# Layer jobs instead of stages: relation table and projection done half a block of nodes at a time inside the two graph layers

## What was changed

Both stages become jobs inside the layers. A job takes half a block, 64 nodes; there are 98, one starts every four groups from group 32 on, and its steps (phases) are spread over the groups that follow, each on its engine, behind that engine's work for the group. Job s takes the nodes at `order[s]`. In the first layer a job leaves its rows of `xt_next`, the nodes' new values in `nodes_a`, and zeros in `nodes_b`; in the second it leaves `xl`, `q` and `kv` in HBM (keys beside values). The scores load all keys from `kv` into SBUF at their start, and TensorE waits for them. In the combining stage the loads of the last of eight parts are issued by SyncE (three of five a set) and ScalarE (two), instead of by SyncE alone.

```diff
+HALF = P // 2
+JOBS = 2 * W
+JOB = 2 * SLOTS * SLOTS
+JOB_REACH = 4 * SLOTS
 class Spot(Group):
+    def job(self, phase):
+        return (self.q - phase) % SLOTS == 0 and self.within(-phase, JOB, JOB + JOBS * SLOTS)
+    def job_at(self, phase):
+        return self.turn(-phase) - JOB // SLOTS
...
+class Layer:
+    def make_index(self, act, x):
+        if x.edge():
+            act.wait_ge(self.s_freed, x.at() + 1)
+            self.nc.scalar.activation(self.index[x.slot()][:, :], self.t["row"][:, bass.ds(x.at() * G, G)], ACT.Copy)\
+                .then_inc(self.s_index, 1)
+    # gather, sum_messages, make_hot, make_block_hot, add_sums: as in aggregate
+    def half_block(self, kind, s, size=HALF):
+        return offsets(self.nc, kind, self.t["order"], s, 1, W * P - size)[0]
...
+def first_layer(nc, m, t, d, x_in, w_all, self_w, bias):
+    SELF, SUM, RELU, KEEP, TABLE, OUT = 0, 1, 2, 3, 3, 6
...
+    # scalar, body of group x
+            a.make_index(act, x)
+            if x.edge(-SLOTS):
+                act.wait_ge(s_met, x.at(-SLOTS) + 1)
+                nc.scalar.activation(t["counts"][...], ps_met[...], ACT.Copy).then_inc(s_counted, 1)
+            if x.job(RELU):
+                s = x.job_at(RELU)
+                act.wait_ge(s_sum, s + 1)
+                if not x.first_job(RELU):
+                    act.wait_ge(s_x, s * 2)
+                    act.wait_ge(s_keep, s)
+                nc.scalar.activation(xts[:, :], summed[:, :], ACT.Relu, bias=bcol[:, :]).then_inc(s_xts, 1)
+            if x.job(OUT):
+                s = x.job_at(OUT)
+                if not x.first_job(OUT):
+                    act.wait_ge(s_st, s * 16)
+                for half in range(2):
+                    act.wait_ge(s_x, s * 2 + (half + 1))
+                    nc.scalar.activation(xo[:, half * COLS:(half + 1) * COLS], ps_x[half][0:HALF, :], ACT.Copy)\
+                        .then_inc(s_out, 1)
...
+    # tensor, behind the group's sums and counts
+            if x.job(SELF):
+                nc.tensor.matmul(ps_self[:, 0:HALF], wself[:, :], t["nodes_a"][:, bass.ds(o, HALF)],
+                                 start=True, stop=True).then_inc(s_self, 1)
+            if x.job(TABLE):
+                for half in range(2):
+                    nc.tensor.matmul(ps_x[half][0:HALF, :], xts[:, :], wrel[:, half * COLS:(half + 1) * COLS],
+                                     start=True, stop=True).then_inc(s_x, 1)
...
+    # vector, behind add_sums
+            if x.job(SUM):
+                v.wait_ge(s_self, s + 1)
+                nc.vector.tensor_tensor(summed[:, :], ps_self[:, 0:HALF], t["nodes_b"][:, bass.ds(o, HALF)], ALU.add)\
+                    .then_inc(s_sum, 1)
+            if x.job(KEEP):
+                nc.vector.tensor_copy(t["nodes_b"][:, bass.ds(o, HALF)], zero_rows[:, 0:HALF]).then_inc(s_zero, 1)
+                v.wait_ge(s_xts, s + 1)
+                nc.vector.tensor_copy(t["nodes_a"][:, bass.ds(o, HALF)], xts[:, :]).then_inc(s_keep, 1)
...
+def second_layer(nc, m, t, d, self_w, bias, wq, wk, wv, bq, bk, bv, g1, be1):
+    SELF, SUM, RELU, ROWS, RES, STD1, NORM1, STD2, NORM2, TURN, SCALE, QKV, OUT = range(13)
...
+    # scalar, body of group x, behind make_index(act, x)
+            if x.job(RELU):    # waits s_sum (VectorE, SUM), s_rows
+                nc.scalar.activation(ht[:, :], summed[:, :], ACT.Relu, bias=bcol[:, :]).then_inc(s_ht, 1)
+            if x.job(STD1):    # waits s_var (VectorE, RES)
+                nc.scalar.activation(moments[0][:, 1:2], moments[0][:, 1:2], ACT.Sqrt, bias=eps[0:HALF, :])\
+                    .then_inc(s_std, 1)
+            if x.job(STD2):    # waits s_var (VectorE, NORM1)
+                nc.scalar.activation(moments[1][:, 1:2], moments[1][:, 1:2], ACT.Sqrt, bias=eps[0:HALF, :])\
+                    .then_inc(s_std, 1)
+            if x.job(SCALE):   # waits s_nt (TensorE, TURN), s_qkv of the job before
+                nc.scalar.activation(n1t[:, :], ps_n[:, 0:HALF], ACT.Identity, scale=gain[:, :], bias=offset[:, :])\
+                    .then_inc(s_n1t, 1)
+            if x.job(OUT):     # waits s_qkv (TensorE, QKV), s_sq of the job before
+                nc.scalar.activation(qkv[:, :], ps_qkv[0:HALF, 0:3 * D], ACT.Copy).then_inc(s_out, 1)
...
 def score(nc, m, t, d, curv, wc, bc):
+        sp.dma_start(t["nodes_k"][:, 0:W * P].rearrange("p (a e) -> p a e", e=D),
+                     d["kv"][:, 0:D].rearrange("(a p) e -> p a e", p=P)).then_inc(s_keys, 16)
...
+        pe.wait_ge(s_keys, 16)
...
 def combine(nc, m, t, d):
+    turns, SHARE = GP // SLOTS, 3
+    def last_part(engine, kind, lo, hi):
...
+                for j in range(lo, hi):
+                    engine.dma_start(rows[q][:, j, :], d["slots"][bass.ds(r[j - lo], P), :]).then_inc(s_rows[q], 16)
...
-        with sp.Fori(0, PARTS) as a:
+        with sp.Fori(0, PARTS - 1) as a:
...
+        last_part(sp, mybir.EngineType.SP, 0, SHARE)
...
+        last_part(act, mybir.EngineType.Activation, SHARE, SET)
```

More of the change, by code:

```diff
@@ L46 @@
 ELSEWHERE = 65536.0
+HALF = P // 2
+JOBS = 2 * W
+JOB = 2 * SLOTS * SLOTS
+JOB_REACH = 4 * SLOTS
+assert all((2 * w * SLOTS + JOB) * G * W >= (w + 1) * K for w in range(W))
 assert GROUPS % PARTS == 0 and GP % SLOTS == 0 and TP + W - 1 <= PAIRS
@@ L435, in batch_rows @@
     return table[bass.ds(x.at(k) * (BT * P), BT * P), :].rearrange("(a p) e -> p a e", p=P)
[L438 to L545, removed]
@@ L548, in batch_of @@
-def batch_of(nodes, x, k=0):
-    return nodes[:, bass.ds(x.at(k) * (BT * P), BT * P)]
 class Group:
@@ L618, in fixed, with first_job @@
         return isinstance(self.i, int)
+    def job(self, phase):
+        return (self.q - phase) % SLOTS == 0 and self.within(-phase, JOB, JOB + JOBS * SLOTS)
+    def job_at(self, phase):
+        return self.turn(-phase) - JOB // SLOTS
+    def first_job(self, phase):
+        return self.near == JOB + phase and self.fixed()
 def walk_edges(engine, body, marks, reach, lead):
@@ L638, in walk_edges @@
         body(Spot(e // SLOTS, e % SLOTS, e))
[L641 to L689, removed]
-            if first and x.live(-SLOTS):
-                act.wait_ge(s_met, x.at(-SLOTS) + 1)
-                nc.scalar.activation(t["counts"][:, bass.ds(x.at(-SLOTS), 1)], ps_met[x.slot(-SLOTS, 2)][0:W, 0:1],
-                                     ACT.Copy).then_inc(s_counted, 1)
-        walk(act, group, 0, SLOTS if first else 0)
-        if first:
-            act.wait_ge(s_counted, GROUPS)
-    @block.gpsimd
-    def _(pool):
@@ new lines, with __init__, gather @@
+class Layer:
+    def __init__(self, nc, m, t, d, xt):
+        self.nc, self.t, self.d = nc, t, d
+        self.xt = xt.rearrange("n (r e) -> (n r) e", r=R)
+        self.index = [m.sb(f"index{q}", [P, G], I32) for q in range(SLOTS)]
+        self.msg = [m.sb(f"msg{q}", [P, G, D]) for q in range(SLOTS)]
+        self.hot = [m.sb(f"hot{h}", [P, G, P]) for h in range(2)]
+        self.block_hot = [m.sb(f"block_hot{h}", [P, G, W], BF16) for h in range(2)]
+        self.ps = [m.ps(f"ps_agg{h}", [D, G, P]) for h in range(2)]
+        self.s_index, self.s_hot, self.s_freed, self.s_acc, self.s_read, self.passed, self.s_block_hot = (
+            m.sem(n) for n in ("a_index", "a_hot", "a_msg_free", "a_added", "a_ps_read", "a_passed", "a_block_hot"))
+        self.s_msg = t["landed"]
+        self.at = add_landed(t, [TURNS * G * 16] * SLOTS)
+    def make_index(self, act, x):
[3 more added lines that the diff above has]
+                .then_inc(self.s_index, 1)
+    def gather(self, pool):
@@ L704, in _ @@
                 g = i * SLOTS + q
-                ring_index(pool, s_index, g + 1, passed)
+                ring_index(pool, self.s_index, g + 1, self.passed)
                 for j in range(G):
-                    pool.indirect_dma_start(msg[q][:, j, :], None, xt,
-                                            bass.IndirectOffsetOnAxis(ap=index[q][:, j:j + 1], axis=0))\
-                        .then_inc(s_msg[q], 16)
+                    pool.indirect_dma_start(self.msg[q][:, j, :], None, self.xt,
+                                            bass.IndirectOffsetOnAxis(ap=self.index[q][:, j:j + 1], axis=0))\
+                        .then_inc(self.s_msg[q], 16)
@@ new lines, in sum_messages, with make_hot @@
+    def sum_messages(self, pe, x):
+        q, h = x.slot(), x.slot(0, 2)
+        pe.wait_ge(self.s_hot, x.at() + 1)
+        pe.wait_ge(self.s_read, x.at() + 1)
+        pe.wait_ge(self.s_msg[q], x.turn() * (16 * G) + (16 * G + self.at[q]))
+        for j in range(G):
+            last = self.nc.tensor.matmul(self.ps[h][:, j, :], self.msg[q][:, j, :], self.hot[h][:, j, :],
+                                         start=True, stop=True)
+        last.then_inc(self.s_freed, 1)
+    def make_hot(self, v, x):
+        self.nc.vector.tensor_tensor(
+            self.hot[x.slot(1, 2)][:, :, :], self.t["iota16"][:, :].unsqueeze(1).to_broadcast([P, G, P]),
```

(269 more changed lines are left out.)

391 lines of the change are left out of this document (236 added, 155 removed).

## The computation

```
# N = 6250 nodes, E = 206250 edges sorted by dst, width 128, 8 relations
def rgcn(x, W, SW, b):                       # a layer, run twice
    xt  = einsum('nd,rde->rne', x, W)        # relation table, 8 rows a node
    agg = segment_sum(xt[rel, src], dst)     # gather by edge, sum by target
    return relu(agg + x @ SW + b)

h  = rgcn(rgcn(x, w1, sl1, b1), w2, sl2, b2)
x  = layernorm(x + h)
n  = layernorm(x) * g1 + be1
q, k, v = n @ Wq + bq, n @ Wk + bk, n @ Wv + bv
s  = sum_over_head(q[src] * k[tgt]) / 4 + (curv @ Wc + bc)    # 8 heads
p  = softmax of s over the edges of one target
x  = x + segment_add(p * v[tgt], to=src) @ Wo + bo
x  = layernorm(x_before + x + ffn(layernorm(x) * g2 + be2))
```

## Baseline

| | |
|---|---|
| median of three runs | 9680.16 us |
| profiled execution, its own time | 9682.77 us |
| span of its profile | 9681.0 us |
| busy: PE, PEld, DVE, ACT, POOL | 6258.6, 5261.1, 5897.8, 2293.3, 6565.0 us |
| layer one, last addition of VectorE (line 812) starts | 2260.55 us |
| layer two, first instruction of VectorE (line 773) starts | 2383.76 us |
| layer two, last instruction of VectorE (line 824) starts | 4563.40 us |
| projection, last instruction of VectorE (line 1064) starts | 4805.11 us |

### Profiler output for the unedited kernel

How to read it: one execution, slowest core, us unless ns; L and a number is a source line. 1 busy time by engine, 2 the same in 40 slices (tenths; PEclk the granted TensorE clock), 3 DMA queues, 4 the chain that set the end, 5 groups by cost and what they waited for, 6 DMA issues and landing times. The chain is left out here.

```text
span 9681.0 us, 165158 instructions
## 1 busy us (share of the span) xinstructions
PE 6258.6 (65%) x29073; PEld 5261.1 (54%) x29074; DVE 5897.8 (61%) x17342; ACT 2293.3 (24%) x6178; POOL 6565.0 (68%) x6719
## 2 busy tenths in 40 slices
PE   6444444446666666666488888888545666666666
PEld 3444444443545455454287888888435556555654
DVE  4444444444555555555588888888845666667655
ACT  3000000001000000000155555555323333333301
POOL 4777777773777777776077777777467777777710
PEclk7555555557555555555655555555556887778758
DMA  6222222223111121111255555555235666656631
GB/s 177 52 52 52 52 52 52 52 52 139 50 51 50 50 50 50 50 50 49 71 137 136 136 137 137 137 136 136 75 87 132 151 151 149 149 147 153 150 88 31
DMA packets 1021255, 922.76 MB, mean 95 GB/s; under 512 B 207753, under 2 KB 899059, under 8 KB 1021095
## 3 DMA queue, kind: packets, MB, share of 16 engines
q0 software_dynamic: 214496, 443.25, 16.8%
q1 hardware_dynamic: 631951, 345.55, 13.8%
q10 hardware_dynamic: 174720, 133.02, 6.8%
HBM read 732.25 MB, written 191.65 MB: 95 GB/s over the span
## 5 line engine op out<-in xcount | busy, mean ns | idle before, releaser
L729 PE MATMUL stage_ps_agg<-stage_hot,stage_msg 128*128 128x128 f32 x6656 | 1714.7, 439 | 1850.3 <-DMA stage_msg<-xt,stage_index 1130.3
L729 PEld LDWEIGHTS stage_ps_agg<-stage_hot,stage_msg 128*128 128x128 f32 x6656 | 1481.8, 328 | 1980.9 <-DVE stage_hot L794 635.6
L1160 POOL DMA_INDIRECT big<-q,stage_index x1664 | 1594.3, 958 | 755.8 <-issue 445.6
L707 POOL DMA_INDIRECT stage_msg<-xt_next,stage_index x1664 | 1663.5, 1000 | 638.8 <-issue 571.2
L812 DVE TENSOR_TENSOR big<-big,stage_ps_agg 128x128 f32 x3328 | 955.3, 287 | 1873.0 <-PE stage_ps_agg L729 1515.9
L1547 POOL DMA_INDIRECT slots<-big,stage_index x1664 | 1667.7, 1002 | 529.3 <-issue 448.1
L707 POOL DMA_INDIRECT stage_msg<-xt,stage_index x1664 | 1587.4, 954 | 569.0 <-issue 474.2
L688 ACT ACTIVATE stage_index<-big 128x4 int32 (+1 forms) x832 | 170.2, 205 | 3998.3 <-PE stage_ps_agg L729 3978.7
L1601 PE MATMUL stage_ps_sums<-stage_hot,big 128*128 128x128 f32 x4160 | 789.8, 358 | 191.1 <-DVE big L1719 185.0
L1591 PE MATMUL stage_ps_val<-nodes_a,big 128*128 x3328 | 663.5, 361 | 359.4 <-ACT big L1506 338.7
L1601 PEld LDWEIGHTS stage_ps_sums<-stage_hot,big 128*128 128x128 f32 x4160 | 726.7, 266 | 237.7 <-DVE big L1719 181.3
(11 more groups left out here) (277 smaller groups left out, 8673.9 us busy)
## 6 DMA issues: line engine op xcount, KB each, us to landing
big<-slots SPq DMA_DIRECT2D x2080, 66.0 KB
big<-in_edge_attr_dram SPq DMA_DIRECT2D x1664, 64.0 KB
stage_trow<-targets ACTq DMA_DIRECT2D x832, 128.0 KB
stage_msg<-xt,stage_index POOLq DMA_INDIRECT x1664
xt_next<-big SPq DMA_DIRECT2D x13, 2048.0 KB, 6.4
stage_msg<-xt_next,stage_index POOLq DMA_INDIRECT x1664
big<-q,stage_index POOLq DMA_INDIRECT x1664
slots<-big,stage_index POOLq DMA_INDIRECT x1664
```

The costliest lines, as they stand in the source:

```text
L707: pool.indirect_dma_start(msg[q][:, j, :], None, xt, bass.IndirectOffsetOnAxis(ap=index[q][:, j:j + 1], axis=0))\
L729: last = nc.tensor.matmul(ps[h][:, j, :], msg[q][:, j, :], hot[h][:, j, :], start=True, stop=True)
L1160: pool.indirect_dma_start(qrow[q][:, j * D:(j + 1) * D], None, d["q"], bass.IndirectOffsetOnAxis(ap=index[q][:, j:j + 1], axis=0))\
```

## Timing with the edit

Slower: a run takes 6.9% more time than it did.

The changed kernel takes 10356.51 us (median of eight, 10345.84 to 10361.56), the kernel before 9683.14 us (9678.97 to 9690.01): a ratio of 1.0694, 95% interval 1.0682 to 1.0706. It is slower, on the side that was forecast, but above the upper end of the range (10240 us).

A forecast was written before the change was run, and what follows sets the result against it. GpSimd's gathers were taken to pace both layers, 5.0 us (5.2 in layer two) per group of four. 9680 - 105 - 200 - 35 + 240 + 500 = 10080 us; forecast 10060, range 9840 to 10240.

The forecast's parts named there:

- the side that was forecast: Whole kernel: slower than before, 10060 us against 9680, chance 0.85.
- what the two stages give back: Relation table and projection removed: 105 and 200 us saved, after trailing jobs (about 20 and 35) and keys' load (about 10).
- the split loads: Last part of the combining stage: two queues make a set 3.0 instead of 3.7 us, 35 us less in 52 sets.
- the size of the hold: Both layers: indices made late behind ScalarE's job steps cost 240 us in layer one and 500 us in layer two.
- the price of one stop: Gather held for a late index: 2.5 us per job in layer one, 2.7 us per two-group loop in layer two.
- sum, Relu, two copies and index add 2.5 us: Layer one: time after VectorE's additions end at 2008.87, next gather due at 2008.82; 2.5 us stall in some 96 jobs.
- a step and the index add about 1.7 us: Layer two: time after VectorE ends at 4208.35 us, with the gather due at 4207.37.
- its own 2.7 us for two groups: Layer two: stall in a loop spanning two groups, taken as 1.3 us for each of some 390 groups, 500 us.
- The forecast's other side: Both layers: index keeps ahead despite job steps, jobs vanish in idle time, some 40 us contention; about 9380 us, chance 0.13.

## Afterwards

### Why the prediction was right in kind and too small in size

**The main cause.** The job steps put waits for VectorE and TensorE into ScalarE's instruction stream ahead of the indices that GpSimd's gathers need. The index of group x + 1 then comes after group x - 1 is summed, a ring of four message slots works as one of two, and GpSimd, which sets the pace of both layers (1.25 us a gather in layer one, 1.30 in layer two), stands idle: 3.7 us before each of 84 gathers in 2000 us of layer one, 2.6 us before each of 303 in 2700 us of layer two. The two layers took 1032.5 us more, and the removed stages gave back 315. This is shown from both sides: with all the work kept and ScalarE's steps moved three groups later in its own stream the kernel took 9290 us instead of 10357, and with no job at all and only such a wait put into the kernel before it took 10509 us instead of 9663.

**Right: what the two stages give back.** The forecast gave 105 us for the relation table and 200 us for the projection, as the length of the two stages less the jobs that trail the layers and the load of the keys. Measured, the gap between the layers' gathers fell by 104.2 us and that between layer two's last gather and the first product with the keys by 210.9 us.

**Right: the split loads.** 35 us were forecast for the last part of the combining stage, with sets of 3.0 instead of 3.7 us. That part, from the last scatter to the last pair sum, took 161.3 instead of 208.7 us, 47 us less; the scores and the combining stage together took 37.5 us less, so about 10 us went elsewhere. No run undid the split alone, but the part took 160.9 us in both runs that moved ScalarE's steps, which have the split, and 208.8 us in the kernel before with only the wait added, which hasn't.

**Wrong: the size of the hold.** The mechanism was forecast; the step that failed is the price of one stop, that is of one gather held for a late index. The forecast of 10060 us took 240 us in layer one and 500 us in layer two for the stops, 740 us; the layers lost 357.5 and 675.0 us, 1032.5. The term that was left out is the time from the end of a late index to the start of the gather, 0.8 us in each stop.

1. The forecast let GpSimd start as soon as the index was written. In layer two an index that GpSimd waits for ended at 3507.52 + 0.19 = 3507.71 us, and the gather started at 3508.51: 0.80 us. In layer one the index that started at 1001.45 us ended at 1001.65, and the gather started at 1002.43: 0.78 us. In the two layers of the kernel before an index is ready long before its gather, so no row of a layer showed this. Another row of the same trace did: the first gather of the scores finds GpSimd idle and its index late, and it starts at 4816.01 us, 0.86 us after that index ended (4814.95 + 0.20).

```profile
4814.95 0.20 ACT L1192 ACTIVATE stage_index<-source 128x4 int32<-128x4 int16 x1 [1.46 <-issue]
...
4816.01 0.94 POOL L1160 DMA_INDIRECT big<-q,stage_index  x1 [248.56 <-ACT stage_index L1192]
```

2. In layer one it said that "sum, Relu, two copies and index add 2.5 us". VectorE's additions ended at 998.99 us, its sum for the job began 0.85 us later, the index ended at 1001.65 and the gather started at 1002.43: 2.66 us to the end of the index, as forecast, but 3.44 us to the gather. For 98 jobs the 0.94 us more make 92 of the 117 us that were missing. With ScalarE's steps moved later, and no gather held, layer one was still 32 us longer than before, a cost of the jobs themselves that the forecast left out; how much of it is paid beside the stops was not measured.

In layer two "a step and the index add about 1.7 us" after VectorE's last slot number. In the four stops of the job between 3506 and 3531 us it was 2.06, 2.25, 2.54 and, where ScalarE waits for TensorE's q, k and v, 3.34 us: 2.55 on average. From VectorE's last slot number to the end of the index it was 1.74 us on average, as forecast; the difference of 0.85 us is nearly all the 0.8 us of the first point. It counts once in a loop of two groups, so 0.43 us for each of 390 groups: 166 of the 175 us that were missing. The forecast had also rounded down: its own 2.7 us for two groups give some 520 us and not 500, and with 166 us that is 690 us, against 675.0 measured. So the 0.8 us, 98 times in layer one and half of it 390 times in layer two, are by this estimate 235 of the 292.5 us by which the hold was forecast too small.

**Wrong as a rival, right as a repair.** The forecast's other side was 9380 us, if the index kept ahead of the gathers despite the steps. It doesn't with the steps where the change put them, but with ScalarE's steps three groups later it does, and the kernel took 9290 us, 90 us less than that forecast.

The Trainium skill, in "Perfetto Trace Analysis", section "Optimization Strategy", says that interleaving stretches whose most-contended engine differs may improve performance. The runs agree: with the gaps closed the kernel is 4.0% faster than before, and most of that (315 of 381 us) is what the two removed stages gave back. The same section of the Trainium skill says that a gap that repeats on the engine that should be saturated can mean too few buffers. Here the repeated gap is on GpSimd, but the four buffers were there, and the order in ScalarE's stream left only two of them in use.

### What to carry to other kernels

An engine that runs ahead to feed a ring (here ScalarE with its indices) must not wait, in the same stream, for work that lies behind the ring: the number of groups by which it stays ahead limits the number of buffers that are in use (one group ahead left two of four here). When steps are added to such an engine, place them by how far ahead it runs and not by the group's number: the same steps three groups later turned +6.9% into -4.0%, and one group later sufficed for nearly all of it. To price a stop of the pacing engine, follow the loop to its next start and include the time that it takes to start after a late release (0.8 us here). Rows in which it never waits can't show that; the first instruction of a stage, for which it does wait, can.

### What the runs showed of the hardware that was not expected

**GpSimd's start after a late index.** From the end of ScalarE's index to the start of a waiting gather it takes 0.8 us (0.78 to 0.81 in the layers' timelines above, 0.86 at the first gather of the scores), against a gap of 0.30 us between gathers that wait for nothing.

**Gathers of layer two that got shorter.** With jobs beside them and ScalarE's steps three groups later, layer two's gathers span 49 us less than in the kernel before. The groups of the page of that run:

```profile
L575 POOL DMA_INDIRECT stage_msg<-xt,stage_index x1664 | 1619.4, 973 | 559.0 <-issue 479.9
L575 POOL DMA_INDIRECT stage_msg<-xt_next,stage_index x1664 | 1614.0, 970 | 534.5 <-issue 513.7
```

A gather took 970 ns on average, against 1000 ns in layer two before; 30 ns in each of 1664 gathers are 50 us. The median of both is about 945 ns; what changed is the number of long ones: 122 take more than 1.1 us, against 244 before. Each of these long gathers, in both kernels, overlaps VectorE's making of the one-hot matrices (in the kernel before lines 794 to 805), but many short ones do so too. That the added work of VectorE moved those instructions against the gathers is a guess that no run tried.

**TensorE's clock in layer one.** In the kernel after, the eight products of a group took 2.05 us at 1009.34 us and, right after the 3.32 us of the job's table products, 1.16 us:

```profile
1009.34 2.05 PE L585 MATMUL stage_ps_agg<-stage_hot,stage_msg 128*128 128x128 f32 x8 [4.92 <-DMA stage_msg<-xt,stage_index]
...
1011.51 3.32 PE L720 MATMUL stage_ps_x<-stage_wrel,stage_xts 128*64 128x512 f32 x4
...
1014.76 1.16 PE L585 MATMUL stage_ps_agg<-stage_hot,stage_msg 128*128 128x128 f32 x8
```

The granted clock was 0.50 (1.2 GHz) in the first of these stretches, 0.55 over the table products and 1.00 (2.4 GHz) in the last. Between 1000 and 2000 us its mean was 0.50 before the change, 1.2 GHz throughout, and 0.59 after it, between the two levels. TensorE doesn't set the pace between the stops, so most of this bought no time. The products ahead of a stop are on its path: they ran at 1.16 us in 16 of 87 jobs between 400 and 2500 us, and the products ahead of the next stop then came 23.1 us later on average instead of 24.1.
